# Values mixed between queries and keys with transfers in quarters, and an attention end turned by TensorE with a deeper last stage

## The diff under test

Projections: entries 1 to 6 take their 20 units in a mixed order, in which each pair of query or key units is followed by one or two units of values; the last entry keeps queries and keys first. The slots of the normalisation's pieces keep their numbers. Rows, their stores and the attended values of layer 1 go in four transfers instead of one or two, each waiting for its own quarter. The weights of the values are loaded ahead of the second half of the first rows.

End of the attention: the last chunk's inverse sums are spread by DVE and turned by TensorE instead of being sent through DRAM, and so are the flags. The weights' parts and the first half of entry 0's attended parts are made in the space of the queries and keys before the decision.

Last stage: rows have four buffers and attended values three; each load is issued as soon as its buffer is free, and the last entry is stored tile by tile.

```diff
+    def last_parts(self):
+        w = self.q_st[:].rearrange("p j n -> p (j n)")[:, 0:2 * KD * D].rearrange("p (s c n) -> p s c n", s=2, c=KD)
+        att = self.k_st[:].rearrange("p j n -> p (j n)")[:, 0:4 * KD * CHUNK].rearrange("p (s g c n) -> p s g c n", s=2, g=KD, c=2)
+        return w, att
...
+        queries_keys = [("qk", u) for u in range(QK)]
+        values = [("v", t) for t in range(NT)]
+        mixed = []
+        for third in range(2):
+            for k, count in enumerate((1, 1, 2)):
+                pair, first = third * KD + k, third * (NT // 2) + k
+                mixed += queries_keys[2 * pair:2 * pair + 2] + values[first:first + count]
+        orders = [values + queries_keys] + [mixed] * (B - 2) + [queries_keys + values]
         def slot_of_qk(e, u):
-            return u + NT if e == 0 else u
+            return orders[e].index(("qk", u))
         def slot_of_v(e, t):
-            return t if e == 0 else t + QK
+            return orders[e].index(("v", t))
...
+                load_first_rows(sp, shared, first_x, x_in, 0)
+                load_weights(sp, shared, 0, weights_in, V_FIRST[0])
                 sp.dma_start(ident[:], ident_in).then_inc(shared.ident_loaded, 16)
-                load_weights(sp, shared, 0, weights_in, V_FIRST[0])
+                load_first_rows(sp, shared, first_x, x_in, 1)
                 sp.dma_start(v_bias[:], bv_in.partition_broadcast(P)).then_inc(v_bias_loaded, 16)
                 load_weights(sp, shared, 0, weights_in, V_FIRST[1])
...
+                for kind, n in orders[e]:
+                    if kind == "v":
+                        if n % (NT // 2) == NT // 2 - 1:
+                            store_v(e, n // (NT // 2))
+                        continue
+                    if n % 2 == 0:
+                        continue
+                    k = n // 2
+                    store_qk(e, k)
+                    if k == 1 and 1 <= e <= ODD_TILES:
+                        load_adj(e - 1)
+                    if k == 2 and layer == 0 and B - 1 - HG <= e < B - 1:
+                        load_keys(sp, shared, scratch, 0, e - (B - 1 - HG))
+                    if k == 4 and 1 <= e <= CHUNKS:
+                        load_queries(sp, shared, scratch, 0, e - 1)
+                    if k == 5 and layer == 1 and e == B - 1:
+                        for i in range(2):
+                            sp.wait_ge(qk_stored[i], 16 * (QK // 4 * B + 1))
+                        for j in range(HG):
+                            load_keys(sp, shared, scratch, 0, j)
...
-            def load_att(e):
-                slots = scratch.o[e * (KD * CHUNKS) + LATE:(e + 1) * (KD * CHUNKS) + LATE]
-                pool.dma_start(att_pair, slots[0:2 * CHUNKS].rearrange("s p n -> p s n")).then_inc(att_loaded, 16)
-                pool.dma_start(att_last, slots[2 * CHUNKS:].rearrange("s p n -> p s n")).then_inc(att_loaded, 16)
-            def load_x(e):
-                pool.dma_start(xs[e % 2], x_in[e].rearrange("(t p) d -> p t d", p=P)).then_inc(x_loaded[e % 2], 16)
-            def store_x1(e):
-                pool.wait_ge(x_added, NT * (e + 1))
-                pool.dma_start(scratch.x1[e].rearrange("(t p) d -> p t d", p=P), xs[e % 2]).then_inc(x1_stored, 16)
+            def load_att(e, c):
+                slots = scratch.o[e * (KD * CHUNKS) + LATE:(e + 1) * (KD * CHUNKS) + LATE].rearrange("s p n -> p s n")
+                pool.wait_ge(att_turned, NT * (e - 1) + (c + 1) * QT)
+                pool.dma_start(att_pair[:, c:2 * CHUNKS:CHUNKS], slots[:, c:2 * CHUNKS:CHUNKS]).then_inc(att_loaded[c], 16)
+                pool.dma_start(att_last[:, c], slots[:, 2 * CHUNKS + c]).then_inc(att_loaded[c], 16)
+            def load_x(e, i):
+                tiles = slice(i * NT // PIECES, (i + 1) * NT // PIECES)
+                if e >= 2:
+                    pool.wait_ge(h_ready, NT * (e - 2) + (i + 1) * NT // PIECES)
+                pool.dma_start(xs[e % 2][:, tiles], x_in[e, i * N // PIECES:(i + 1) * N // PIECES].rearrange("(t p) d -> p t d", p=P)).then_inc(x_loaded[e % 2], 16)
+            def store_x1(e, i):
+                tiles = slice(i * NT // PIECES, (i + 1) * NT // PIECES)
+                pool.wait_ge(x_added, NT * e + (i + 1) * NT // PIECES)
+                pool.dma_start(scratch.x1[e, i * N // PIECES:(i + 1) * N // PIECES].rearrange("(t p) d -> p t d", p=P), xs[e % 2][:, tiles]).then_inc(x1_stored, 16)
...
-                        pool.wait_ge(att_turned, NT * (e + 1))
-                        load_att(e + 1)
-                    store_x1(e)
+                    for i in range(PIECES):
+                        store_x1(e, i)
+                        if e < 2 and e + 1 < B:
+                            load_att(e + 1, i)
                     if e + 2 < B:
-                        pool.wait_ge(x1_stored, 16 * (e + 1))
-                        pool.wait_ge(x_free, NT * (e + 1))
-                        load_x(e + 2)
-                pool.wait_ge(x1_stored, 16 * B)
+                        pool.wait_ge(x1_stored, 16 * PIECES * (e + 1))
+                    for i in range(PIECES):
+                        if e >= 2 and e + 1 < B:
+                            pool.wait_ge(unit_done, (e - 1) * ENTRY_SLOTS + ENTRY_SLOTS // 2 + 2 * i)
+                            load_att(e + 1, i)
+                        if e + 2 < B:
+                            load_x(e + 2, i)
+                pool.wait_ge(x1_stored, 16 * PIECES * B)
...
-            if layer == 1:
-                sp.wait_ge(flagged, GROUPS + 2)
-                sp.dma_start(scratch.flags.rearrange("a p -> p a"), any_zero[:]).then_inc(flags_stored, 16)
             store(LAST_CHUNK - 2)
-            store_inverse(LAST_CHUNK - 1)
-            if layer == 1:
-                sp.wait_ge(flags_stored, 16)
-                sp.dma_start(flags[:], scratch.flags).then_inc(flags_loaded, 16)
-            load_divisor(LAST_CHUNK - 1)
...
+                act.wait_ge(scored, LAST)
+                act.wait_ge(shared.last_w_loaded, 32)
+                act.wait_ge(shared.last_att_loaded[0], 16)
+                last_parts_high(nc, act, shared, parts_high)
...
+                if d == LAST_CHUNK - 1:
+                    nc.vector.tensor_copy(inverse_wide[:], inverse[:, d % 2, 0:HG * QT].rearrange("p (j u) -> p u j", j=HG).unsqueeze(3).broadcast_to([P, QT, HG, HD])).then_inc(spread, 1)
+                    return
...
             def divide(d):
                 dve.wait_ge(pv_done, d + 1)
-                dve.wait_ge(divisor_loaded, 16 * HG * (d + 1))
                 if d >= 2:
                     dve.wait_ge(out_stored[d % 2], 16 * (d // 2))
+                if d == LAST_CHUNK - 1:
+                    dve.wait_ge(spread_turned, 1)
+                    nc.vector.tensor_copy(divisor[:, d % 2], t_ps[:, 0, 0:CHUNK]).then_inc(spread, 1)
+                    dve.wait_ge(spread, 2)
+                else:
+                    dve.wait_ge(divisor_loaded, 16 * HG * (d + 1))
                 nc.vector.tensor_tensor(out_t[:, d % 2], o_ps[:, 0:CHUNK], divisor[:, d % 2], ALU.mult).then_inc(out_ready, 1)
...
+                if x == LAST + TRAIL - 1:
+                    divide(LAST_CHUNK - 2)
...
+                last_parts_low(nc, dve, shared, parts_high, parts_low)
             divide(LAST_CHUNK - 1)
             if layer == 1:
-                dve.wait_ge(flags_loaded, 16)
-                nc.vector.reduce_max(shared.decision[:], flags[:], axis=mybir.AxisListType.X).then_inc(shared.decided, 1)
+                dve.wait_ge(flags_turned, 1)
+                nc.vector.reduce_max(shared.decision[:], t_ps[0:1, 1, 0:P], axis=mybir.AxisListType.X).then_inc(shared.decided, 1)
...
+            pe.wait_ge(spread, 1)
+            for u in range(QT):
+                last = nc.tensor.transpose(t_ps[:, 0, u * P:(u + 1) * P], inverse_wide[:, u].rearrange("p j f -> p (j f)"), ident[:])
+            last.then_inc(spread_turned, 1)
+            if layer == 1:
+                pe.wait_ge(flagged, GROUPS + 2)
+                nc.tensor.transpose(t_ps[0:1, 1, 0:P], any_zero[:], ident[:]).then_inc(flags_turned, 1)
...
+def last_parts_high(nc, act, shared, ready):
+    w_parts, att_parts = shared.last_parts()
+    att = shared.last_attended(0).rearrange("p (g c) n -> p g c n", g=KD)
+    nc.scalar.activation(w_parts[:, 0], shared.last_weights(), ACT.Copy).then_inc(ready, 1)
+    for c in range(2):
+        nc.scalar.activation(att_parts[:, 0, :, c], att[:, :, c], ACT.Copy).then_inc(ready, 1)
+def last_parts_low(nc, dve, shared, ready, done):
+    w_parts, att_parts = shared.last_parts()
+    att = shared.last_attended(0).rearrange("p (g c) n -> p g c n", g=KD)
+    dve.wait_ge(ready, 1)
+    nc.vector.tensor_tensor(w_parts[:, 1], shared.last_weights(), w_parts[:, 0].bitcast(F32), ALU.subtract).then_inc(done, 1)
+    for c in range(2):
+        dve.wait_ge(ready, c + 2)
```

(150 more changed lines are left out.)

103 lines of the change are left out of this document (33 added, 70 removed).

## The program it belongs to

```python
h = jnp.maximum(_layernorm(x, axis=-1), 0.0)
x = x + layer0(h, adj)
h = jnp.maximum(_layernorm(x, axis=-1), 0.0)
x = x + layer1(h, adj)

# layer0: q, k, v = h @ W + b, split in heads
scores = jnp.einsum('bhqd,bhkd->bhqk', q, k) / sqrt(HD) + beta * adj
scores = jnp.where(adj > 0, scores, -9e15)
out = softmax(scores) @ v
# layer1
a = jnp.einsum('bnhd,bmhd->bhnm', q, k) * SCALE + adj
a = softmax(jnp.where(all(a == 0, axis=-1), -inf, a))   # nan_to_num after it
out = (a @ v) @ Wo.T + bo
```

## Where the time went without the edit

| | us |
|---|---|
| median of three runs | 3754.16 |
| lowest, highest | 3753.15, 3755.98 |
| profiled execution, its own time | 3757.65 |
| its span | 3755.8 |
| PE busy | 3640.1 (97%) |
| DVE busy | 3157.6 (84%) |
| ACT busy | 2929.7 (78%) |
| POOL busy | 734.7 (20%) |

### Its profile

How to read it: one execution, slowest core, us unless ns; L and a number is a source line. 1 busy time by engine, 2 the same in 40 slices (tenths; PEclk the granted TensorE clock), 3 DMA queues, 4 the chain that set the end, 5 groups by cost and what they waited for, 6 DMA issues and landing times. The chain is left out here.

```text
span 3755.8 us, 87023 instructions
## 1 busy us (share of the span) xinstructions
PE 3640.1 (97%) x31680; PEld 2887.9 (77%) x31680; DVE 3157.6 (84%) x5863; ACT 2929.7 (78%) x5373; POOL 734.7 (20%) x298
## 2 busy tenths in 40 slices
PE   8998999999999999999889999999999999999978
PEld 6887777777777777777777877777777777777768
DVE  6665999999999999998655579999999999999965
ACT  3233999999999999998222269999999999999951
POOL 1223445352617171600000000000000000000026
PEclk9999999999999999999899999999999999999989
DMA  6666435353434444442777744444343435343428
GB/s 241 238 232 225 142 97 149 89 151 102 144 104 132 131 120 136 115 125 70 251 263 264 262 156 133 122 125 140 114 133 105 140 101 152 92 149 93 140 93 288
DMA packets 336753, 569.16 MB, mean 152 GB/s; under 512 B 59025, under 2 KB 242290, under 8 KB 336338
## 3 DMA queue, kind: packets, MB, share of 16 engines
q1 hardware_dynamic: 325330, 518.01, 44.1%
q0 software_dynamic: 11008, 45.62, 3.7%
HBM read 386.47 MB, written 176.95 MB: 150 GB/s over the span
## 5 line engine op out<-in xcount | busy, mean ns | idle before, releaser
L888 DVE CUSTOM_DVE_ANT_0 rows_attend<-s_ps_attend,bias_shared 128x1024 f32<-128x1024 f32 x1536 | 1842.0, 1218 | 53.4 <-PE s_ps_attend L961 4.0
L852 ACT ACTIVATE rows_attend<-rows_attend,neg_max_attend 128x1024 f32<-128x1024 f32 x1536 | 1785.0, 1162 | 4.4 <-DVE neg_max_attend L888 4.4
L974 PEld LDWEIGHTS t_ps_attend<-ident_shared,rows_attend 128*128 128x128 f32 x12288 | 1403.8, 141 | 324.7 <-ACT rows_attend L852 162.6
L974 PE MATMUL t_ps_attend<-ident_shared,rows_attend 128*128 128x128 f32 x12288 | 1617.2, 274 | 4.5 <-ACT rows_attend L852 2.0
L733 ACT COPY probs_attend<-t_ps_attend 128x512 f32<-128x512 f32 x1920 | 1119.8, 584 | 126.4 <-PE t_ps_attend L974 125.4
L961 PE MATMUL s_ps_attend<-k_st_shared,q_st_shared 128*128 128x512 f32 x3072 | 1089.3, 436 | 8.0 <-DVE neg_max_attend L888 4.7
L733 DVE COPY probs_attend<-t_ps_attend 128x512 f32<-128x512 f32 x1152 | 792.0, 688 | 138.1 <-PE t_ps_attend L974 137.2
L988 PE MATMUL o_ps_attend<-probs_attend,v_attend 128*32 128x256 f32 x12288 | 742.2, 382 | 2.1 <-DVE out_t_attend L902 2.1
L988 PEld LDWEIGHTS o_ps_attend<-probs_attend,v_attend 128*32 128x32 f32 x12288 | 360.9, 109 | 337.0 <-issue 139.6
L961 PEld LDWEIGHTS s_ps_attend<-k_st_shared,q_st_shared 128*128 128x128 f32 x3072 | 465.0, 191 | 10.7 <-issue 9.2
L608 PE MATMUL unit_ps_project<-h_t_project,w_parts_project 128*128 128x512 f32 x1728 | 421.4, 399 | 5.8 <-DVE bias_shared L513 5.8
(11 more groups left out here) (50 smaller groups left out, 1321.1 us busy)
## 6 DMA issues: line engine op xcount, KB each, us to landing
q_st_shared<-q_parts SPq DMA_DIRECT2D x768, 128.0 KB, 3.1
k_st_shared<-k_parts SPq DMA_DIRECT2D x768, 128.0 KB, 2.7
bias_shared<-in_adj SPq DMA_DIRECT2D x128, 512.0 KB, 7.1
q_parts<-bias_shared SPq DMA_DIRECT2D x24, 1024.0 KB, 4.6
k_parts<-bias_shared SPq DMA_DIRECT2D x24, 1024.0 KB, 4.0
v_attend<-v_rows SPq DMA_DIRECT2D x48, 512.0 KB, 4.0
divisor_attend<-inverse_sums SPq DMA_DIRECT2D x768, 32.0 KB, 1.9
attended_t<-out_t_attend SPq DMA_DIRECT2D x192, 128.0 KB, 1.7
```

What stands on the lines that cost most here:

```text
L852: nc.scalar.activation(rows[:, n % 4], rows[:, n % 4], ACT.Exp, bias=neg_max[:, n // TILES % 2, t:t + 1], scale=-1.0, accum_out=row_sums[: ...
L888: nc.vector.tensor_tensor_reduce(out=rows[:, n % 4], in0=s_ps[:, n % 2], in1=shared.bias_of(layer, b)[:, q], scale=-1.0, scalar=BIG, op0=A ...
L974: last = nc.tensor.transpose(t_ps[:, (2 * n + half) % T_BANKS, k * P:(k + 1) * P], rows[:, n % 4, half * HALF + k * P:half * HALF + (k + 1 ...
```

## A guess before measuring

The prediction took PE, at 97% of the span, to bound the kernel. Its terms, 22 + 4 + 9 + 5 + 6 = 46 us, came off the time before to give 3708 us, range 3688 to 3728.

## Timing with the edit

Change in run time: -2.3%.

The kernel after takes 3667.07 us (median of four runs, 3664.8 to 3669.21) against 3754.22 us before (median of four as well): a ratio of 0.9767, with a 95% interval of 0.975 to 0.9784. That is 87 us less, where the prediction said 46, and the time lies under its range of 3688 to 3728.

The account below looks back on a forecast made before the run.

Parts of the forecast that it names:

- the chain from stores to ScalarE, DVE and PE: Layer 1's projections: ScalarE waits up to 9.5 us for 1 MB stores, making `relu_low` and `normalise` late and PE idle.
- Layer 1's projections: Stage before layer 1's attention: 22 of 36 us of PE's waits won, clock included, the DMA having limited room.
- two helps for one trouble: Projections: values between the pairs give each store more time; quarters keep long transfers from standing before it; no separate sizes.
- 39 us of such waits: Layer 1's projections: ScalarE's waits for 1 MB stores of query or key parts, up to 9.5 us each, 39 in all.
- The last stage: Kernel's end: deeper buffers take the waits for rows, 6 of the remaining 14 us, with DMA at 275 GB/s and 0.83.
- Layer 0's projections: Stage before layer 0's attention: fewer waits of the same kind, 4 us won.
- The end of layer 1's attention: Decision comes 9 us earlier with the divisor turned by TensorE; last stage's first product gains 5 us from parts made beforehand.
- The end of layer 0's attention: Layer 0's attention end runs beside the next stage, so it gives nothing.
- The strongest way to end slower: Layer 1's projections: transfers limit, quarters delay stores; 20 us new waits, only 9 us won, 3765 us; slower has chance 0.03.

## Looking back

### Why the prediction was wrong

The direction was right, and so was the chain from stores to ScalarE, DVE and PE. The sum, 46 us, was half of the 89.6 us between the two profiles (87 by the medians), because three of its terms were too small. By size:

**Layer 1's projections, the main cause: 22 us foreseen, 47.4 measured.** The prediction saw 36 us of PE's waits in this stage and took 22 for them and the clock, on the ground that the DMA, at 259 GB/s, had little room. That term failed in both halves. PE's idle time went from 39.4 to 7.8 us (31.6 us), and the same 1,824 or so matmuls took 350.0 us of busy time instead of 365.7 (15.7 us), at a mean granted clock of 0.98 instead of 0.94. The DMA moved 293 GB/s at a share of 0.83 in the shorter stage. It was not short of bandwidth; it had been asked in bursts. The page "TensorE: Matmul & The Clock Gate" of the Trainium skill, section "What's actually happening", says that the clock is gated to half or released by how busy the engine has been. The kernel with the old order of units and whole transfers agrees: three transposes behind an idle time of 5 to 6 us took 0.87 to 0.90 us there, and 0.49 at full clock. Beside the kernel after it has 29.8 us more of idle time and 12.7 us more of busy time, so an idle time of 5 us cost about 7 (an estimate from these two figures).

What removed the waits is shown by undoing the parts. With the old order of units and the quarters kept the stage took 358.6 us, with whole transfers and the mixed order kept 363.9, with both as before 400.4, against 357.7 with neither undone. Either one is enough, and together they give 42.7 us in this stage, hardly more than one. (The other 4.7 us of the 47.4 come with the rest of the change; 3.8 of them lie in the stage's first 48 us, and their cause was not tried.) The prediction named both, and treated them as two helps for one trouble, of which a part would stay; in fact either took all but a few us of it away. What counts is how long a single wait is, and how far PE gets meanwhile. With both undone PE's idle time was ScalarE's wait less 3.5 to 3.8 us in each of seven entries (9.8 us of wait gave 6.3 of idle time, 7.5 gave 3.9, 5.1 gave 1.7), 31.7 us in all. With the old order and quarters ScalarE still waited 68.3 us for its stores, the same as the 68.8 before, but never over 4.4 us at a time, and PE lost 0.6 us behind the longest. With the mixed order and whole transfers all waits but one, of 8.7 us in the first entry, were under 5 us, and PE lost 4.9 us behind that one and at most 0.7 behind any other. The prediction had counted 39 us of such waits, those for key parts in a part of the stage, and only their sum. Where the 3.5 us come from is read from the kernel's text and was not tried: turned rows have two places in PSUM, and a turn waits until DVE has read the one two before it, which comes behind ScalarE's piece and so behind its wait; PE does what lies before that turn in its own order, and then stands.

Why a 1 MB store took that long: in the old order with whole transfers POOL issues 3 MB of attended values and rows in 2.5 us, beside the stores that SP issues, and at the stage's 262 GB/s these alone are 12 us of transfer (an estimate). The Trainium skill's page "DMA: Bandwidth & Descriptors", section "Issuing engines are not separate DMA queues", says that transfers of all issuing engines run on the same 16 DMA engines and interleave; that kernel's trace agrees, with one wait of 7.5 to 9.8 us for a store of query or key parts behind such a burst in each of six entries, and one of 5.1 us in the seventh, where POOL issues only the 1.5 MB of rows. Quarters of the same bytes issued together still took 33.6 of the 41.8 us away that the spread quarters took, and waiting for each quarter the other 8.2 (6.3 by the medians of the whole kernel). That the size does so much may in part be that POOL needs 8.0 us to issue the pieces; this was not tried, and the rest is open.

**The last stage: 6 us foreseen, 14.6 measured.** The prediction took 275 GB/s at a share of 0.83 for a near limit, and so gave deeper buffers 6 of 14 us. The stage now moves 328 GB/s at 0.95, and PE is busy 102.8 of 105.8 us. With two buffers of rows and two of attended values put back alone it took 117.8 us and moved 295 GB/s, so the depth is worth 12.0 us and the other 2.6 come with the rest of the stage's changes. The low rate was not a limit but the wait for a buffer: a load of rows was issued only when the store out of its buffer had landed. Whether the third place for attended values is needed was not tried.

**Layer 0's projections: 4 us foreseen, 9.8 measured.** Two terms were missed. The first turn starts at 9.0 us instead of 12.5, since DVE now normalises before it splits the weights (in the trace before the split held it from 10.4 us on, after a wait of 2.7 us); it starts at 9.0 us with the first loads in their old order too. The other is the wait of 5.8 us in the last entry, at a clock of 0.88: it is gone because the loads of the first group's queries and keys are spread over the entries. With these put back into one entry, and the first loads' order with them, the stage took 361.7 us, of which 14.1 are one wait of PE, behind a wait of ScalarE of 20.3 us for a store; the first loads' order is 0.6 us of it. The mixed order itself costs this stage 3 to 5 us: it took 339.3 us with the old order and the quarters, 344.6 with both, and 340.7 and 343.9 with whole transfers; a part of it is that the turns then wait 1.1 to 1.3 us for DVE in four of the entries, and the rest was not taken apart. So the whole kernel with the old order, at 3662.9 us, is no slower than the one with the mixed order at 3667.1; the intervals of the two ratios overlap.

**The end of layer 1's attention: 9 and 5 us foreseen, 15.8 measured.** This step held. The inverse sums and flags no longer go through DRAM: the reduction that makes the decision starts 1.3 us after the last product with the values ends, and started 11.1 us after it before. The last stage's products start 5.9 us after that reduction, where they had started 11.8 us after it, since their parts are made beforehand. These are 9.8 and 5.9 us, close to the 9 and 5 foreseen.

**The end of layer 0's attention: nothing foreseen, 2.0 us measured.** It held in kind; PE's wait at the next stage's first turn went from 3.3 to 1.9 us.

**The strongest way to end slower** was that more and smaller transfers delay the stores. It did not happen: the stores' longest wait fell from 9.5 to 4.5 us.

### What to carry to other kernels

Look at the longest single wait, not at the sum: here waits of ScalarE of up to 4.4 us, 68 us in all, cost next to nothing, and with both remedies taken out each longer one cost TensorE its length less some 3.5 us, and together about 0.4 of that again in clock. So ask how far the bounding engine gets before it needs what stands behind the wait. A DMA share of 0.72 to 0.83 in a stage with stalls is no proof of a limit; see first whether large transfers are issued in a burst, or only when a buffer is returned. Where two remedies act on the same burst, try each alone: here the mixed order beside quarters gave 0.9 us in its stage, no more than executions differ, and cost some 5 us in another.

### What the runs showed of the hardware that was not expected

The core's DMA moved 328 GB/s at a share of 0.95 over 106 us, with 1.5 MB loads and 768 KB stores, where 277 at 0.83 had looked like near to full. Beside 3 MB in 12 pieces, which POOL issued at 0.57 to 0.72 us each, ScalarE waited at most 5.9 us for a 1 MB store of another queue, and beside the same bytes in three pieces, issued in 2.5 us, 9.8 us.
